# Head of the first cross-attention computed inside the tail of the first self-attention of a two-layer decoder

### What does this kernel compute?

```python
# x: (4, 1024, 256)   ctx: (4, 154, 256)   16 heads
x = layernorm(x + L0_self_attention(x))                  # causal, 16 dims a head, first stage
x = layernorm(x + L0_cross_attention(x, ctx, ctx))       # 64 dims a head, second stage
...
# inside the cross-attention:
q = (x @ Wq.T + bq).reshape(n, lq, 16, 64)
k = (ctx @ Wk.T + bk).reshape(n, lk, 16, 64)
v = (ctx @ Wv.T + bv).reshape(n, lk, 16, 64)
scores = einsum('nqhd,nkhd->nqkh', q, k) / sqrt(64)
out = einsum('nqkh,nkhd->nqhd', softmax(scores, over k), v).reshape(n, lq, 1024) @ Wo.T + bo
```

### What was edited?

Nine tasks of the head, and the three that stood in steps 0 and 1 (queries of the second unit, second half of the values), move into the first stage. Their buffers are laid over those of the first stage that are no longer read at that point; the context and the first 1024 rows of x are loaded there too. On TensorE they stand between the last group's value matmuls and the output projection of the last batch. The rest of the values stays in the second stage, ahead of step 0. Four small scalings on VectorE move ahead of the tail.

```diff
+    EARLY = [("x", 0, 0), ("x", 0, 1)] + [("k", 0, i) for i in range(4)]
+    EARLY += [("q", 0, 0), ("q", 0, 1), ("v", 0, 0), ("q", 1, 0), ("q", 1, 1), ("v", 0, 1)]
...
 # sync, first stage
+            sp.wait_ge(a_free, a_slots(UNITS))
+            sp.dma_start(ctxT_e[:, :, 0:K], t["ctxT"][0].rearrange("(c p) n -> p c n", p=P)).then_inc(ctx_loaded, 16)
+            sp.wait_ge(x_stored, 16 * NT * (B - 1))
+            sp.wait_ge(pv_done, 8 * (G * B - 1))
+            for h in range(2):
+                sp.dma_start(X2_e[:, h, :, :], x1_dram[0, h * 512:(h + 1) * 512, :]
+                             .rearrange("(n p) d -> p n d", p=P)).then_inc(x2_loaded[h], 16)
             reciprocals(G * B - 1)
...
 # tensor, first stage
+            def early_slot(key):
+                if C_SLOT[key] >= 3:
+                    pe.wait_ge(c_act, C_SLOT[key] - 2)
+                return c_bank(key)
+
+            pe.wait_ge(o_free, 2 * G * B)
+            pe.wait_ge(rest_loaded, 16 * 13)
+            pe.wait_ge(x2_loaded[0], 16)
+            pe.wait_ge(ctx_loaded, 16)
+            for key in EARLY:
+                k = early_slot(key)
+                if key[0] == "x":
+                    for i in range(2 * KC):
+                        last = nc.tensor.transpose(psO[:, k, i * P:(i + 1) * P],
+                                                   X2_e[:, 0, 2 * key[2] + i // KC, (i % KC) * P:(i % KC + 1) * P], ident[:, :])
+                if key[0] == "k":
+                    for a in range(2):
+                        last = gemm(psO[:, k, a * K:(a + 1) * K],
+                                    lambda c: wk_x0[:, c, (2 * key[2] + a) * P:(2 * key[2] + a + 1) * P],
+                                    lambda c: ctxT_e[:, c, 0:K], KC)
+                if key[0] == "q":
+                    pe.wait_ge(c_act, C_FREED[("x", 0, 1)])
+                    last = gemm(psO[:, k, :], lambda c: wq_x0[:, c, (2 * key[1] + key[2]) * P:(2 * key[1] + key[2] + 1) * P],
+                                lambda c: XT2_e[:, c, 0:512], KC)
+                if key[0] == "v":
+                    last = gemm(psO[:, k, :], lambda c: ctxT_e[:, c, 0:P],
+                                lambda c: wv_x0[:, c, key[2] * 512:(key[2] + 1) * 512], KC)
+                last.then_inc(c_full, 1)
+
             pe.wait_ge(a_free, na.n)
             pe.wait_ge(ot_scaled, KC * B - 1)
             for j in range(NT):
...
 # scalar, first stage: after its last copy out of psO, one copy to XT2_e, kb_e, qx_e or v0_e for each key of EARLY
+            act.wait_ge(late_scaled, 4)
+            for key in EARLY:
+                act.wait_ge(c_full, C_SLOT[key])
...
 # vector, first stage: the four scalings from its end to ahead of add_bias(B - 1)
...
 # second stage
-            load_x(0)
-            load_ctx(0)
-            load_x(1)
...
-            for s in range(2):
-                transpose_x(0, s)
-            for i in range(4):
-                project_keys(0, i)
-            for i in range(2):
-                queries(0, i)
-            project_values(0, 0)
             pe.wait_ge(rows_cleared, 1)
             project_value_rest(0, 0)
...
-        return ("q", m // 4 + 1, m % 4) if m % 4 < 2 and m // 4 + 1 < NU else None
+        return ("q", m // 4 + 1, m % 4) if m % 4 < 2 and 2 <= m // 4 + 1 < NU else None
...
-        if n == 0 and l in (0, 1):
+        if n == 0 and l in (0, 1) and (b or l):
             return "vr" if l else "v", b, 1
```

More of the change, by code:

```diff
@@ L120, in decoder_kernel, with second_buffers @@
     wv_x0 = sb("wv_x0", [P, KC, H * XD], F32, x0_weights)
+    def second_buffers(name, ctx):
+        ctxT, ctxR = sb("ctxT" + name, [P, KC, KP], F32, ctx), sb("ctxR" + name, [P, KC, 4, 32], F32, ctx)
+        wo_x0, v0r = sb("wo_x0" + name, [P, NP, D], F32, ctx), sb("v0r" + name, [P, 2, G, P], F32, ctx)
+        ptr, nmx = sb("ptr" + name, [P, 2, 512], F32, ctx), sb("nmx" + name, [P, 2, 4], F32, ctx)
+        psx, prx = sb("psx" + name, [P, 3, 4], F32, ctx), sb("prx" + name, [P, 3, 4], F32, ctx)
+        hconv, hconvb = sb("hconv" + name, [P, FH, 3], F32, ctx), sb("hconvb" + name, [P, FH], F32, ctx)
+        one, X2 = sb("one" + name, [P, 1], F32, ctx), sb("X2" + name, [P, 4, NT // 2, D], F32, ctx)
+        XT2, kb = sb("XT2" + name, [P, KC, S], F32, ctx), sb("kb" + name, [P, 2, NP, K], F32, ctx)
+        v0, qx = sb("v0" + name, [P, 2, H * XD], F32, ctx), sb("qx" + name, [P, 2, 2, 512], F32, ctx)
+        return wo_x0, ctxT, ctxR, v0r, ptr, nmx, psx, prx, hconv, hconvb, one, X2, XT2, kb, v0, qx
+    early_stage = ExitStack()
+    (_, ctxT_e, _, _, _, _, _, _, _, _, _, X2_e, XT2_e, kb_e, v0_e, qx_e) = second_buffers("_early", early_stage)
+    early_stage.close()
     first_stage = ExitStack()
@@ L147, in decoder_kernel @@
     W_AT = 12
+    x2_loaded = [top.enter_context(nc.semaphore(f"x_x_loaded{i}")) for i in range(2)]
+    ctx_loaded, late_scaled = top.enter_context(nc.semaphore("x_ctx_loaded")), top.enter_context(nc.semaphore("f_late_scaled"))
+    c_full, c_act = top.enter_context(nc.semaphore("x_c_full")), top.enter_context(nc.semaphore("x_c_freed_by_act"))
     def sem0(name):
@@ L225, in late_tile, with queries_task, out_task, values_task @@
         return ps[:, j % 4 // 2, at:at + D]
+    NU = B * NC * G
+    NM = 4 * NU
+    HALVES = B * NC
+    def queries_task(m):
+        return ("q", m // 4 + 1, m % 4) if m % 4 < 2 and 2 <= m // 4 + 1 < NU else None
+    def out_task(m):
+        o = m // 4 - G - 1
+        return ("o", o) if m % 4 == 2 and 0 <= o else None
+    def values_task(m):
+        return m // 4 - 1 if m % 4 == 3 and m >= 4 else None
+    def side_task(m):
+        h, l = m // 16, m % 16
+        b, n = h // NC, h % NC
+        if l in (4, 5) and h + 1 < HALVES:
+            return "x", h + 1, l - 4
+        if n == 0 and l in (0, 1) and (b or l):
+            return "vr" if l else "v", b, 1
+        if n == 1 and b + 1 < B and l in (0, 1, 8, 9):
+            return "k", b + 1, (0, 1, 8, 9).index(l)
+        if n == 1 and b + 1 < B and l in (12, 13):
+            return "vr" if l == 13 else "v", b + 1, 0
+        return None
@@ new lines, in decoder_kernel, with first_step, chunk_from, spread_from @@
+    STRIDE = 8 // SPILL
+    def first_step(f):
+        return 32 * f + 61
+    def chunk_from(m, n):
+        for f in range(SPILL):
+            c, r = divmod(m - n - first_step(f), STRIDE)
+            if r == 0 and 0 <= c < FH:
+                return FH * f + c
+        return None
+    def spread_from(m, n):
+        for f in range(SPILL + 1):
+            if m - n == first_step(f):
+                return f
+        return None
+    def row_tasks(m, part):
+        out = []
+        if part == 0 and chunk_from(m, 1) is not None:
+            out.append(("h", chunk_from(m, 1), 1))
+        if part == 1 and spread_from(m, -2) is not None:
+            out += [("tq", spread_from(m, -2), 0), ("tq", spread_from(m, -2), 1)]
+        if part == 1 and spread_from(m, -1) is not None:
+            out.append(("fi", spread_from(m, -1), 0))
+        if part == 1 and spread_from(m, 0) is not None:
+            out.append(("fi", spread_from(m, 0), 1))
+        if part == 1 and chunk_from(m, 0) is not None:
+            out.append(("h", chunk_from(m, 0), 0))
+        if part == 1 and spread_from(m, 40) is not None and spread_from(m, 40) < SPILL - 1:
+            out += [("ym", spread_from(m, 40), 0), ("ym", spread_from(m, 40), 1)]
+        return out
@@ new lines, in decoder_kernel, with number_slot @@
+    EARLY = [("x", 0, 0), ("x", 0, 1)] + [("k", 0, i) for i in range(4)]
+    EARLY += [("q", 0, 0), ("q", 0, 1), ("v", 0, 0), ("q", 1, 0), ("q", 1, 1), ("v", 0, 1)]
+    C_SLOT, C_FREED, C_OWNER = {}, {}, []
+    def number_slot(key):
+        C_SLOT[key] = len(C_OWNER) + 1
+        C_OWNER.append("dve" if key[0] in ("o", "vr", "h", "ym") else "act")
+        C_FREED[key] = C_OWNER.count(C_OWNER[-1])
+    for key in EARLY + [("vr", 0, 0)]:
+        number_slot(key)
+    for m in range(NM + 4):
+        if queries_task(m):
+            number_slot(queries_task(m))
+        for key in row_tasks(m, 0):
+            number_slot(key)
+        if out_task(m):
+            number_slot(out_task(m))
+        if values_task(m) is not None:
+            number_slot(("pv", values_task(m), 0))
+            number_slot(("pv", values_task(m), 1))
+        if m < NM and side_task(m):
+            number_slot(side_task(m))
+        for key in row_tasks(m, 1):
+            number_slot(key)
@@ L227, in decoder_kernel, with c_bank @@
+    for o in range(NU - G, NU):
+        number_slot(("o", o))
+        if o == NU - 2:
+            for s in range(2):
+                number_slot(("ym", SPILL - 1, s))
+    C_KEYS = list(C_SLOT)
+    def c_bank(key):
+        return (C_SLOT[key] - 1) % 2
     with nc.Block() as block:
@@ L545, in _ @@
             copy_out(G * B - 1, 1)
+            act.wait_ge(late_scaled, 4)
+            for key in EARLY:
+                act.wait_ge(c_full, C_SLOT[key])
```

(34 more changed lines are left out.)

### What did one profiled run look like?

One profiled execution on the slowest core, in us unless ns is written; L12 is line 12 of the kernel. 1 busy time (PEld: TensorE's weight loads), 2 busy tenths in 40 slices (PEclk: granted clock), 3 DMA queues, 4 the chain that ended last, 5 costly groups with the idle time before them and its releaser, 6 DMA issues. The chain is left out here.

```text
span 2343.2 us, 32739 instructions
## 1 busy us (share of the span) xinstructions
PE 2013.2 (86%) x11274; PEld 1122.7 (48%) x11274; DVE 1439.8 (61%) x2698; ACT 1207.0 (52%) x2758; POOL 726.3 (31%) x1040
## 2 busy tenths in 40 slices
PE   6899799889998589999999985989899967798886
PEld 3344344334342345555555553556566643344444
DVE  4665576566773365666887985494844345567655
ACT  2355445544655166555787781557642314364352
POOL 4251220120010200021553551384833322343323
PEclk8899999999998799999999998999999978899998
DMA  6536433543531200000111013110001156645321
GB/s 153 118 66 151 81 64 83 92 83 66 75 58 39 67 22 5 28 26 8 55 53 43 35 44 145 53 46 10 30 28 52 45 118 125 125 86 113 79 63 41
DMA packets 134471, 156.56 MB, mean 67 GB/s; under 512 B 38446, under 2 KB 104882, under 8 KB 134211
## 3 DMA queue, kind: packets, MB, share of 16 engines
q1 hardware_dynamic: 134306, 154.48, 28.7%
HBM read 99.16 MB, written 46.86 MB: 62 GB/s over the span
## 5 line engine op out<-in xcount | busy, mean ns | idle before, releaser
L535 ACT ACTIVATE pbuf_sb<-psB 128x512 f32<-128x512 f32 (+1 forms) x608 | 330.2, 573 | 267.5 <-PE psB L413 216.2
L721 DVE TENSOR_REDUCE negm_sb<-psA 128x1 f32<-128x640 f32 (+6 forms) x352 | 351.8, 1027 | 180.5 <-PE psA L401 173.6
L1263 ACT ACTIVATE pw_sb<-psA,nmx_sb 128x154 f32<-128x154 f32 x512 | 192.3, 390 | 133.3 <-DVE nmx_sb L1408 133.3
L410 PE MATMUL psB<-qst_sb,kst_sb 99*128 99x512 bf16 (+3 forms) x768 | 239.3, 342 | 16.7 <-issue 6.3
L399 PE MATMUL psA<-kst_sb,qst_sb 96*128 96x512 bf16 (+3 forms) x768 | 201.6, 339 | 26.3 <-DVE negm_sb L721 25.3
L1408 DVE TENSOR_REDUCE nmx_sb<-psA 128x4 f32<-128x616 f32 x128 | 102.0, 797 | 124.6 <-PE psA L1032 124.2
L427 PE MATMUL psO<-pbuf_sb,V_sb 128*32 128x512 f32 (+3 forms) x1536 | 166.2, 513 | 11.0 <-ACT OT_sb L521 8.9
L410 PEld LDWEIGHTS psB<-qst_sb,kst_sb 99*128 99x128 bf16 x768 | 76.1, 100 | 183.7 <-ACT pbuf_sb L535 127.4
L2940 DVE TENSOR_REDUCE negm_sb<-psA 128x2 f32<-128x320 f32 x256 | 116.3, 481 | 71.2 <-PE psA L2703 69.6
L2823 ACT ACTIVATE pb_sb<-psB 128x512 f32<-128x512 f32 x160 | 93.4, 600 | 117.8 <-PE psB L2713 113.3
L985 PE MATMUL psO<-XT_sb,wq_x_sb 128*128 128x512 f32 x256 | 121.0, 596 | 0.0
(11 more groups left out here) (306 smaller groups left out, 4317.3 us busy)
## 6 DMA issues: line engine op xcount, KB each, us to landing
qst_sb<-parts_dram SPq DMA_DIRECT2D x192, 128.0 KB, 4.5
parts_dram<-parts_sb SPq DMA_DIRECT2D x32, 384.0 KB, 2.6
kst_sb<-parts_dram SPq DMA_DIRECT2D x96, 128.0 KB, 7.6
OTC_sb<-OT_sb SPq DMA_DIRECT2D x128, 64.0 KB, 5.7
rden_sb<-dens_dram SPq DMA_DIRECT2D x128, 64.0 KB, 2.2
x_dram<-X_sb SPq DMA_DIRECT2D x64, 128.0 KB, 1.7
y_dram<-yw_sb SPq DMA_DIRECT2D x16, 512.0 KB, 2.8
Y_sb<-y_dram SPq DMA_DIRECT2D x16, 512.0 KB, 9.0
```

What stands on the lines that cost most here:

```text
L410: last = nc.tensor.matmul(psB[:, k, at:at + hi - lo], kst[0:MAX_ROWS, gg % 3, h, i * P:(i + 1) * P], qst[0:MAX_ROWS, gg % 3, h, lo:hi], st ...
L535: nc.scalar.activation(pbuf[:, key % 2, heads[0]:heads[-1] + 1, lo:hi], psB[:, (nb.n - 1) % 2, 0:len(heads) * (hi - lo)] .rearrange("p (h ...
L721: nc.vector.tensor_reduce(out=negm[:, gg % 2, heads[0]:heads[-1] + 1, j], in_=psA[:, (na.n - 1) % 2, :].rearrange("p (h n) -> p h n", h=le ...
L1263: last = nc.scalar.activation(pw[:, m % 2, h, :], psA[:, m % 2, at:at + K], ACT.Exp, bias=nmx[:, m % 2, h:h + 1], accum_out=psx[:, m % 3, ...
```

### How long did it take before?

| what | us |
|---|---|
| median of the timed runs | 2337.58 |
| the profiled execution, its own time | 2344.96 |
| the profiled execution, its span | 2343.2 |
| TensorE busy in the span | 2013.2 (86%) |
| VectorE busy in the span | 1439.8 (61%) |
| last value matmul of the first stage to first scores of the second | 768.9 to 817.9 |
| last normalised tile of the first stage ends | 797.43 |
| last memset ahead of the rest of the values ends | 806.50 |
| scores of steps 0, 1, 2, 3 of the second stage start | 817.90, 822.25, 826.61, 828.04 |
| granted TensorE clock, 770 to 780, 780 to 790, 790 to 800, 800 to 806, 806 to 812, 812 to 824 | 0.84, 0.65, 0.52, 0.50, 0.87, 1.00 |

### What did the forecast say?

It took one serial chain to bound the kernel, from the last group's output moves through projection, normalising, store and loads to the first scores. Terms -12.3 - 4 + 7.5 = -8.8 us, 1.3 given back: 2330 us, range 2323 to 2336.

### Did it help?

Change in run time: -0.34%.

The changed kernel takes 2330.1 us, the median of 20 runs (2325.09 to 2336.89), against 2337.51 us before (20 runs, 2333.9 to 2342.66). The ratio is 0.9966, 95% interval 0.9957 to 0.9975: between 5.8 and 10.1 us less of 2337.5.

A forecast was written before the change was run, and what follows sets the result against it.

The forecast's parts named there:

- only the clearing on GpSimd and the rest of the values stay ahead of the scores, 12.3 us less: Head of the second stage: scores start about 6 us after the block's end, not 18.3, so 12.3 us less.
- three tasks less in steps 0 and 1 are worth 4 us at step 2: Steps 0 and 1 lose three tasks of 1.8 us without a TensorE gap: about 4 us ahead of step 2.
- the projection stands behind the tasks and moves the tail by 7.5 us: First stage's tail: projection's second half starts at about 789, not 781.4, moving the normalising chain by about 7.5 us.
- 1.3 us go back to a low clock in the first steps: First steps: the clock stays low while they have little TensorE work, giving 1.3 us back.
- The feared case: Early tasks at half clock or awaiting ScalarE's copies move tail 17 us or more: about 2343 us; slower 0.07.

### Why was the prediction right?

The times here are counted from ScalarE's last copy of outputs out of psO in the first stage, the last event that the kernels share, and the middle of the second stage is a copy of outputs (ox_sb) some 340 us behind it. The main cause of the measured gain is that the head of the cross-attention left the serial stretch behind the first stage's end: from the beginning of the second stage to its first scores the kernel before takes 18.31 us and the changed one 6.06. Of these 12.3 us the tail of the first stage takes 7.1 back, and 4.8 more come from three tasks that left steps 0 and 1. Both the expected direction and time held: 2330 us was predicted (2323 to 2336) and 2330.1 measured.

- The step "only the clearing on GpSimd and the rest of the values stay ahead of the scores, 12.3 us less" held: 12.25. TensorE started 2.35 us into the stage (2.4 expected), and the rest of the values took 3.78 us at half clock (3.5 expected).
- The step "three tasks less in steps 0 and 1 are worth 4 us at step 2" was a little small: 4.8. The scores of step 2 came 8.7 us behind those of step 0 before the change and 4.0 with it; with only nine tasks early, and the three left in their steps, it was 9.0.
- The step "the projection stands behind the tasks and moves the tail by 7.5 us" held: 7.1. The kernel that gave the projection its old place, with the same twelve tasks, showed that this is a matter of place: the tail then moved by 0.7 us, the second stage began 6.4 us earlier than in the changed kernel, and the kernel took 2324.57 us.
- The step "1.3 us go back to a low clock in the first steps" came out at 0.3 in one trace of the changed kernel (9.9 us ahead at step 2, 9.6 in the middle of the stage) and at 1.0 in its repeat (10.4 and 9.4). The clock was indeed low in places (0.78 and 0.79 from 50 to 58 us after the copy in the first, 0.50 from 54.6 to 58.6 in the repeat), and the lead fell to 8.6 us at step 4 and to 7.9 at step 6; but from step 8 on it was back at 9.6 and 9.5. Two small errors (4.8 for 4, 7.1 for 7.5) went the same way. By the traces of the stretch the gain is 9.6 us (9.4 in the repeat), and by the timed medians 7.4, in an interval from 5.8 to 10.1. The two agree within the interval; that the medians met the forecast to 0.1 us is luck.
- The feared case, a tail that moves by 17 us because tasks run at half clock or wait on ScalarE's copies, didn't come: the granted clock was 1.00 from the last copy of psO until 28 us after it (0.96 in the repeat), and between the tasks there was one wait of 0.3 us.

Hiding the loads is a part of it, not the whole. With only the loads early the kernel took 2333.44 us, 4 us less than before. The intervals of the timed runs overlap with those of the full change, so it is the traces that size this part: the first scores came 3.5 us earlier, and the middle of the stage 3.0 us, where the full change has 9.6. The Trainium skill, "DMA: Bandwidth & Descriptors", section "Rules for kernel authors", says for overlapping DMA with compute: "Issue the DMA early, do compute, wait on its semaphore late". The trace agrees, for with the loads early the first transposes start with the stage, where they had waited 4.2 us into it.

Of the three tasks taken from steps 0 and 1, the changed kernel has nothing in its traces: they cost the tail 5.2 us in their place ahead of the projection, and with nine tasks early the middle of the stage was reached at the same time (339.8 and 339.9 us after the last copy of psO). What stays open is the difference of the medians for these two (2325.71 for nine, 2330.1 for twelve), which their traces don't show in the stretch that was changed. In the mended order, with the projection in its old place, twelve early tasks reach the middle of the stage 3.8 us ahead of nine (335.3 and 339.1).

### What carries over to other kernels?

Work moved into an idle stretch is free only where its length fits between what it waits for and what waits behind it in the same engine's order: here 19 us of work stood ahead of a matmul that could have started 8 us sooner, while a second idle stretch of the same engine, behind that matmul, stayed empty. Split the work at that matmul: with four of the twelve tasks behind it the next stage began 6.4 us earlier. When single executions differ by more than the effect, count from a fixed event just before the change to one well behind it.

### What did the runs show of the hardware?

The spread of single executions arises in a few places, and the granted clock differs there. But for three early loads and four scalings the kernels do the same work up to the tail of the first stage, and the seven profiled executions (before, changed, loads alone, nine tasks, twelve in the mended order, the repeat of the changed kernel, nine in the mended order) reached its last copy of psO at 768.99, 760.41, 755.28, 761.34, 761.01, 759.39 and 765.08 us. From 50 to 100 us, for one, the clock was 0.73 in the profile before and 0.86 in that of the changed kernel. From the copy to the middle of the second stage two executions of the changed kernel took the same time within 0.2 us, though some steps on the way were 1.6 us apart. From 95 to 585 us after it all seven traces ran in step: the distance of each from the kernel before changed by less than 0.2 us, but for a few single copies.

Later on, short stretches at half clock move a profile by as much as the change. In the last stage, the second cross-attention with its feed-forward block, the first trace of the changed kernel lost 5.1 us against its repeat between two ScalarE copies (+1152.1 and +1169.6 in the first, +1151.3 and +1163.7 in the repeat), and got 2.6 of it back in the next 30 us. Windows of the first trace; the clock of the repeat is 1.00 in both:

```profile
1912.00:1916.00 4.00, 2.29 (x8) 1.08 (x7) 2.04 (x6) 1.75 (x4) 2.03 (x3) 0.50 0.60 124
1916.00:1920.00 4.00, 3.77 (x14) 1.49 (x13) 1.08 (x3) 1.20 (x2) 0.00 (x0) 0.68 0.94 145
```

The Trainium skill, "TensorE: Matmul & The Clock Gate", section "Part 1: The HAM clock gate (the "warmup" mystery)", says that "the default state is throttled, and activity releases the throttle". The traces agree: the clock stood at 0.50 in the changed kernel after 13 us in which TensorE was idle, and at 1.00 in the first 28 us of the tail, which the early tasks and the projection fill (TensorE busy for 23.6 of them); the kernel before, with its idle time there, has 0.84 and 0.65 in its tail.

One load came in at two times. The reciprocals are there, and VectorE's scaling starts, 11.1 us after the last copy of psO in four traces (before, both of the changed kernel, and loads alone) and 12.4 to 12.5 in the three others (nine tasks early, and both kernels with the projection in its old place). The DMA packets in the traces tell the two groups apart. In each of the three late ones a packet of 16384 bytes on a queue of the kind "instruction" (q8 in the third part of the page), which took 0.9 to 1.4 us, runs beside the load: it starts at +10.3, +10.2 and +7.8. The last packet of the load's queue ends at +11.7, +11.5 and +11.6 there, and at +10.2 to +10.4 in the four early ones, which have no such packet from +6.5 to +13. The load is four times sixteen packets of 4096 bytes, and in each of the three late traces one of them starts late by itself, within 0.03 us of the end of the big packet (+11.25 and +11.27, +11.09 and +11.10, +9.21 and +9.18), 0.5 to 1.1 us behind the start of the fifteen others of its part. So a load of the program's own code held up one packet of sixteen, and with it everything that waits for the load, by about 1.3 us. No run moved that packet alone, but the four early traces and the three late ones differ by it. It is why the tail kept 0.7 us in the kernel with the projection in its old place: 1.25 from this, less 0.5 because the projection now ran at full clock (0.74 us from its start to the first residual, and 1.26 before).
